# Second attention of a two-layer vision tower: scores before the projection, one normalising step instead of two, the residual sum behind the routing

### Which function is being tuned?

```python
# attention of layer 1; h: [128 images, 17 tokens, 128]
n1 = layernorm(h)
q, k, v = split(n1 @ qkv_w.T)                       # 8 heads of 16
scores = q @ k.T * scale
masked = where(allow, scores, -inf)                 # sparse mask: top 11 keys of 17, gated by image
h = h + (softmax(masked) @ v) @ proj_w.T + proj_b   # r
# mixture of layer 1, applied to z = layernorm(r)
z = layernorm(h)
u = layer_norm(z, ln_in_g, ln_in_b)                 # a second normalising, what routes and feeds the experts
gate = softmax((u @ router_w + router_b) / 0.7); top 2 of 16 experts
moe_out = mix of 2 experts(u) + 0.25 * shared(u)
out = h + z + moe_out + feed_forward(layer_norm(moe_out))
```

### Which lines change?

- TensorE: both tiles' scores of pair p come before the projection of p-2; before, the projection stood between them. The projection and the turning wait for the residual addition itself (`attention_added`).
- ScalarE: the heads of pair p-1 are taken at the end of step p, ahead of the exponential of p; before, they were taken one step later behind the norm. The norm of p-3 is one activation a tile, straight to u, in place of two; the negations of the means are gone from ScalarE.
- GpSimd: it negates the means and works out one scale and one shift for u (three small operations more, one fewer, each step).
- VectorE: the two operations that make the sparse keys (the second of them at L1602) come right behind the sums, ahead of the residual. The sum r + z is no longer made in each step; behind the routing and the shared expert it is made in 19 operations, one a tile, from a scale and a shift.

```diff
 # TensorE, each step p
         scores(p, 0)
-        project(p - 2)
         scores(p, 1)
+        project(p - 2)
 # TensorE, project and turn_out
+        pe.wait_ge(attention_added, p)                       # project(p), p > 0
-        pe.wait_ge(out_moments, min(p + 2, last + 1))
+        pe.wait_ge(attention_added, min(p + 2, last + 1))    # turn_out(p)
 # ScalarE, each step p
         norm_out(p - 3)
-        take_heads(p - 2)
         ...
-        negate_out(p - 2)
         take_probs(p - 1, 1)
         spread_keys(p + 2, HEADS // 2, HEADS)
+        take_heads(p - 1)
         exp(p)
 # ScalarE, norm_out
-        act.activation(z_of(p, g), R[t], ACT.Identity, bias=out_shift, scale=out_rs)
-        act.activation(Z[t], z_of(p, g), ACT.Copy, scale=out_rs2)
+        act.activation(Z[t], R[t], ACT.Identity, bias=u_shift, scale=u_scale)
 # GpSimd, norm_out
+        out_neg = out_mean * minus_one
-        pool.wait_ge(out_negated, p + 1)
-        out_shift = out_neg * out_rs
         out_rs2 = (out_ve2 + eps) ** -0.5
+        u_scale = out_rs * out_rs2
+        u_shift = out_neg * u_scale
 # VectorE, each step p
         sums(p - 1)
+        sparse_keys(p)
         residual(p - 2)
-        sparse_keys(p)
         drop_keys(p)
         shift(p)
-        add_normed(p - 3)      # R += z, then the logits
+        take_logits(p - 3)     # the logits alone
 # VectorE, behind the routing and the shared expert's sums
+    def add_normed():
+        z_scale = out_rs + 1.0
+        z_shift = out_neg * out_rs
+        for t in range(TILES[1]):
+            R[t] = R[t] * z_scale[t] + z_shift[t]
+    add_normed()
     experts(1)
```

More of the change, by code:

```diff
@@ L264, in vit_tower @@
         falling_i = sb("falling_i", [P, 16], I32)
-        mhalf = sb("mhalf", [P, 5])
+        mhalf, minus_one = sb("mhalf", [P, 5]), sb("minus_one", [P, 5])
         eps = sb("eps", [P, 5])
@@ L285, in vit_tower @@
         in_mv, out_mv = sb("in_mv", [TT, TILES[1], 2]), sb("out_mv", [TT, TILES[1], 2])
-        in_ve, in_rs, in_neg, in_shift, out_ve, out_rs, out_neg, out_shift, out_var, out_ve2, out_rs2, drop_gate = (
-            sb(n, [TT, TILES[1]]) for n in ("in_ve", "in_rs", "in_neg", "in_shift", "out_ve", "out_rs", "out_neg",
-                                            "out_shift", "out_var", "out_ve2", "out_rs2", "drop_gate"))
+        in_ve, in_rs, in_neg, in_shift, out_ve, out_rs, out_neg, out_var, out_ve2, out_rs2, u_scale, u_shift, z_scale, z_shift, drop_gate = (
+            sb(n, [TT, TILES[1]]) for n in ("in_ve", "in_rs", "in_neg", "in_shift", "out_ve", "out_rs", "out_neg", "out_var",
+                                            "out_ve2", "out_rs2", "u_scale", "u_shift", "z_scale", "z_shift", "drop_gate"))
         l3, e3 = sb("pattern_logits", [P, 3]), sb("pattern_weights", [P, 3])
@@ L319, in vit_tower @@
         qkv_ps, qkv0_sb = sem("qkv_ps"), sem("qkv0_sb")
-        in_moments, in_negated, in_rstd, in_xn, in_turned = (
-            sem(n) for n in ("in_moments", "in_negated", "in_rstd", "in_xn", "in_turned"))
+        in_moments, in_rstd, in_xn, in_turned = (
+            sem(n) for n in ("in_moments", "in_rstd", "in_xn", "in_turned"))
         in_xnT, in_bias, q_zeroed, pooled_sb, gate_cols = (
@@ L329, in vit_tower @@
             sem(n) for n in ("spread", "pT_ps", "pT_sb", "oT_ps", "own_inverted"))
[L330 to L333, removed]
+        oT_sb, v_zeroed, attention_added, out_moments, out_rstd = (
+            sem(n) for n in ("oT_sb", "v_zeroed", "attention_added", "out_moments", "out_rstd"))
+        u_sb, uT_ps, uT_sb, logit1_ps = (
+            sem(n) for n in ("u_sb", "uT_ps", "uT_sb", "logit1_ps"))
         shared_up, shared_hid, shared_y = (
@@ L466, in vit_tower @@
         xn_of = (xn, Rb)
[L468 to L472, removed]
         ff_xn, ff_xnT = (xn, Rb), (xnT[:, :, 0:TT], xnT_odd)
@@ L650, in _ @@
             seq.mark(pool.memset(mhalf[:], -0.5))
+            seq.mark(pool.memset(minus_one[:], -1.0))
             seq.mark(pool.memset(eps[:], EPS))
@@ L719, in norm_in @@
                     seq.step(pool.tensor_tensor(in_ve[:, at], in_mv[:, at, 1], eps[0:TT, 0:n], ALU.add))
+                    seq.mark(pool.tensor_tensor(in_neg[:, at], in_mv[:, at, 0], minus_one[0:TT, 0:n], ALU.mult))
                     seq.step(pool.tensor_tensor(in_rs[:, at], in_ve[:, at], mhalf[0:TT, 0:n], ALU.pow))
-                    pool.wait_ge(in_negated, c + 1)
                     pool.tensor_tensor(in_shift[:, at], in_neg[:, at], in_rs[:, at], ALU.mult).then_inc(in_rstd, 1)
@@ L751, in norm_out @@
                     seq.step(pool.tensor_tensor(out_var[:, at], out_mv[:, at, 1], out_rs[:, at], ALU.mult))
+                    seq.mark(pool.tensor_tensor(out_neg[:, at], out_mv[:, at, 0], minus_one[0:TT, 0:n], ALU.mult))
                     seq.step(pool.tensor_tensor(out_ve2[:, at], out_var[:, at], out_rs[:, at], ALU.mult))
-                    pool.wait_ge(out_negated, p + 1)
-                    seq.mark(pool.tensor_tensor(out_shift[:, at], out_neg[:, at], out_rs[:, at], ALU.mult))
                     seq.step(pool.tensor_tensor(out_ve2[:, at], out_ve2[:, at], eps[0:TT, 0:n], ALU.add))
-                    pool.tensor_tensor(out_rs2[:, at], out_ve2[:, at], mhalf[0:TT, 0:n], ALU.pow).then_inc(out_rstd, 1)
+                    seq.step(pool.tensor_tensor(out_rs2[:, at], out_ve2[:, at], mhalf[0:TT, 0:n], ALU.pow))
+                    seq.step(pool.tensor_tensor(u_scale[:, at], out_rs[:, at], out_rs2[:, at], ALU.mult))
+                    pool.tensor_tensor(u_shift[:, at], out_neg[:, at], u_scale[:, at], ALU.mult).then_inc(out_rstd, 1)
                 for c in range(len(CHUNKS)):
@@ L987, in project @@
                     pe.wait_ge(oT_sb, p + 1)
+                    if p:
+                        pe.wait_ge(attention_added, p)
                     if p >= 2:
@@ L1024, in attention1 @@
                         scores(p, 0)
-                    if 0 <= p - 2 <= last:
-                        project(p - 2)
                     if p <= last and DUOS[p][1] > 1:
@@ L1030, in attention1 @@
                         gates()
+                    if 0 <= p - 2 <= last:
+                        project(p - 2)
                     if p + 2 <= last:
@@ L1216, in attention1 @@
                 act.wait_ge(l1_loaded, 16 * 15)
[L1218 to L1221, removed]
                 def norm_in(c):
@@ L1278, in norm_out @@
                     act.wait_ge(out_rstd, p + 1)
[L1279 to L1294, removed]
+                    for t in range(t0, t0 + n):
+                        act.activation(Z[0:TT, t, :], R[0:TT, t, :], ACT.Identity,
+                                       bias=u_shift[:, t:t + 1], scale=u_scale[:, t:t + 1]).then_inc(u_sb, 1)
                 def take_heads(p):
@@ L1328, in attention1 @@
                 for c in range(len(CHUNKS)):
-                    negate_in(c)
                     if c:
@@ L1362, in attention1 @@
                         spread_keys(p + 2, HEADS // 2, HEADS)
+                    if 0 <= p - 1 <= last:
+                        take_heads(p - 1)
                     if p <= last:
@@ L1649, in residual @@
                     dve.wait_ge(in_bias, (t0 + n - 1) // G + 1)
-                    seq.step(dve.tensor_tensor(R[0:TT, t0:t0 + n, :], bank(7)[0:TT, 0:n * D]
-                                               .rearrange("p (g d) -> p g d", g=n), R[0:TT, t0:t0 + n, :], ALU.add))
+                    dve.tensor_tensor(R[0:TT, t0:t0 + n, :], bank(7)[0:TT, 0:n * D].rearrange("p (g d) -> p g d", g=n),
+                                      R[0:TT, t0:t0 + n, :], ALU.add).then_inc(attention_added, 1)
+                    dve.wait_ge(attention_added, p + 1)
                     for t in range(t0, t0 + n):
@@ L1657, in residual, with take_logits @@
                     ins.then_inc(out_moments, 1)
-                def add_normed(p):
+                def take_logits(p):
                     t0, n = DUOS[p]
-                    dve.wait_ge(u_sb, t0 + n)
-                    seq.mark(dve.tensor_tensor(R[0:TT, t0:t0 + n, :], R[0:TT, t0:t0 + n, :], z_pair(p)[:, 0:n, :], ALU.add))
                     dve.wait_ge(logit1_ps, p + 1)
-                    seq.sync()
                     dve.tensor_tensor(logits[0:TT, t0:t0 + n, :], bank(3)[0:TT, 256:256 + 16 * n].rearrange("p (g e) -> p g e", e=16),
@@ L1675, in attention1 @@
                         sums(p - 1)
+                    if p <= last:
+                        sparse_keys(p)
                     if 0 <= p - 2 <= last:
                         residual(p - 2)
-                    if p <= last:
-                        sparse_keys(p)
                     if p <= last:
@@ L1846, in _ @@
                                          ALU.mult, ALU.add).then_inc(shared_ready, 1)
+            def add_normed():
+                seq.mark(dve.tensor_scalar(z_scale[:], out_rs[:], 1.0, None, ALU.add))
+                seq.step(dve.tensor_tensor(z_shift[:], out_neg[:], out_rs[:], ALU.mult))
```

(5 more changed lines are left out.)

### What did one profiled run look like?

One profiled execution on the slowest core, in us unless ns is written; L12 is line 12 of the kernel. 1 busy time (PEld: TensorE's weight loads), 2 busy tenths in 40 slices (PEclk: granted clock), 3 DMA queues, 4 the chain that ended last, 5 costly groups with the idle time before them and its releaser, 6 DMA issues. The chain is left out here.

```text
span 684.9 us, 11793 instructions
## 1 busy us (share of the span) xinstructions
PE 417.0 (61%) x3268; PEld 359.9 (53%) x3269; DVE 324.9 (47%) x1078; ACT 248.7 (36%) x715; POOL 299.7 (44%) x399
## 2 busy tenths in 40 slices
PE   5960800039988825747587567380019999993497
PEld 5930600028888825535466456260019888883266
DVE  1698770014443339068677763670003444441961
ACT  0050300015566615626646724230005545451242
POOL 4287427754444424214453453167743444442210
PEclk9995555559999975568887965595559999997699
DMA  8996944112111222600000000101121122212301
GB/s 325 364 180 136 263 192 122 49 48 60 58 48 56 49 77 79 245 1 1 1 1 1 2 0 1 62 25 41 41 56 43 56 58 62 62 46 67 92 17 50
DMA packets 53290, 53.75 MB, mean 78 GB/s; under 512 B 10141, under 2 KB 48837, under 8 KB 52101
## 3 DMA queue, kind: packets, MB, share of 16 engines
q1 hardware_dynamic: 46853, 42.87, 22.0%
q0 software_dynamic: 6400, 10.42, 4.9%
HBM read 34.53 MB, written 18.73 MB: 78 GB/s over the span
## 5 line engine op out<-in xcount | busy, mean ns | idle before, releaser
L1378 ACT ACTIVATE scratch<-M,expert_b 128x128 f32<-128x128 f32 x360 | 101.5, 371 | 129.3 <-PE M L1066 129.2
L816 POOL DMA_INDIRECT expert_out<-scratch,rows_now x90 | 86.9, 965 | 90.4 <-DVE scratch L1820 80.3
L1066 PE MATMUL M<-scratch 128*128 128x128 f32 x720 | 102.8, 288 | 10.7 <-DVE scratch L1800 8.9
L1076 PE MATMUL PS<-region,scratch 128*128 x720 | 96.8, 278 | 10.9 <-ACT scratch L1378 9.5
L1066 PEld LDWEIGHTS M<-scratch 128*128 128x128 f32 x720 | 90.2, 197 | 20.0 <-issue 7.8
L1076 PEld LDWEIGHTS PS<-region,scratch 128*128 128x128 f32 x720 | 87.6, 192 | 13.5 <-issue 13.3
L792 POOL DMA_INDIRECT expert_in<-normed,choice x72 | 74.5, 1035 | 23.0 <-issue 21.5
L1059 PE MATMUL PS<-identity,scratch 128*128 128x128 f32 x90 | 14.8, 287 | 100.7 <-DMA scratch<-expert_in 100.7
L1059 PEld LDWEIGHTS PS<-identity,scratch 128*128 128x128 f32 x90 | 11.1, 148 | 101.2 <-DMA scratch<-expert_in 54.0
L738 POOL TENSOR_TENSOR scratch<-packed_heads,own_inverse 119x952 f32<-119x952 f32 x19 | 34.6, 1840 | 55.1 <-DVE own_inverse L1643 55.1
L1800 DVE COPY scratch<-region 128x512 f32 x90 | 41.6, 465 | 34.8 <-PE M L1066 29.4
(11 more groups left out here) (251 smaller groups left out, 827.7 us busy)
## 6 DMA issues: line engine op xcount, KB each, us to landing
region<-in_L_ffn_ew_dram SPq DMA_DIRECT2D x2, 4096.0 KB, 14.5
expert_in<-packed_heads SPq DMA_DIRECT2D x11, 516.0 KB, 11.7
scratch<-expert_in SPq DMA_DIRECT2D x22, 258.0 KB
region<-in_L_ffn_w_dram SPq DMA_DIRECT2D x2, 2048.0 KB, 23.7
region<-in_x_dram SPq DMA_DIRECT2D x2, 1920.0 KB, 16.0
region<-expert_out SPq DMA_DIRECT2D x8, 238.0 KB
scratch<-expert_out SPq DMA_DIRECT2D x8, 238.0 KB
expert_out<-scratch,rows_now POOLq DMA_INDIRECT x90, 2.2
```

The lines of the kernel that those rows point to most:

```text
L816: pool.indirect_dma_start(out=ys_dram, out_offset=bass.IndirectOffsetOnAxis(ap=rows_now[:, grp % 2, g:g + 1].bitcast(U32), axis=0), in_=ys ...
L1066: ins = pe.matmul(M[:, slot, P * c:P * (c + 1)], w1_now[:, slot % 2, P * c:P * (c + 1)], xsT[:, slot, :], start=True, stop=True)
L1076: ins = pe.matmul(y_bank[slot], hidT[:, slot, P * c:P * (c + 1)], W2[layer][:, bass.ds(expert, 1), c, :].rearrange("p a d -> p (a d)"), st ...
L1378: ins = act.activation(hidT[:, g, P * c:P * (c + 1)], M[:, g, P * c:P * (c + 1)], (ACT.Gelu, ACT.Silu)[layer], bias=B1[layer][:, bass.ds(e ...
```

### What were the times without the change?

| what | value |
| --- | --- |
| median of 3 runs | 686.94 us |
| profiled execution, its time and its span | 686.65 us, 684.9 us |
| TensorE matmul busy | 417.0 us (61%) |
| VectorE busy | 324.9 us (47%) |
| GpSimd busy | 299.7 us (44%) |
| ScalarE busy | 248.7 us (36%) |
| mean granted TensorE clock | 0.782 |
| two spreads of probabilities on GpSimd, 1.84 us each | once a step |
| first norm on ScalarE (L1284), second (L1289), two tiles each | 0.86 and 0.68 us a step |
| residual sum on VectorE (L1662) | 0.42 us a step |

### What was expected?

The prediction took the second attention's steps as bound by a loop through three engines. Savings of 8.4 us in six full steps, 1.5 in the others and 4 in the tail made about 14 us less: 673 us, range 667 to 680.

### What happened to the run time?

The kernel now needs 2.4% less time.

The kernel after takes 670.89 us (median of 4 runs, 669.31 to 671.01), before 687.09 us; the ratio is 0.9758, with an interval of 0.974 to 0.9776. That is 16.2 us less; the forecast was 14 less, within 667 to 680.

The account below looks back on a forecast made before the run.

Parts of the forecast that it names:

- The early heads and the early keys remove the wait: Second attention's steps: VectorE's 2 to 3 us idle for the projection should go; with the sum, about 3 us a step.
- the price of the early keys: Second attention: sparse keys right behind the sums meet the start of GpSimd's spread; 1.4 us charged in every step.
- The second key operation takes 1.80 instead of 0.44 us in every step: Second attention, L1602: right behind the sums it takes 1.80 us instead of 0.44; 1.4 us charged in every step.
- Up to 0.5 us a step, because the heads come ahead of the exponential, which the sum r + z no longer hides: Second attention: ScalarE fetches heads before the exponential, no longer hidden behind the sum; gives back up to 0.5 us.
- The forecast step of 11.6 us: Second attention: a step falls from 13.0 to about 11.6 us; six full steps give 8.4 us, the others 1.5 together.
- the sum's 0.42 us: Second attention, VectorE: the sum r + z, 0.42 us, leaves each step, within the gain of about 3 us a step.
- The tail: From the last sums to the last logits: 18 us falls to an estimated 14, so 4 us less.
- The 19 sums behind the routing: Behind the routing: about 6 us of sums fall where VectorE idles 47.6 us and cost nothing.
- The other side: Second attention: ScalarE and VectorE wait in turn, exponential 2 us late every step, kernel about 689 us; chance of slower 0.04.

### Why was the prediction right, and which of its steps were not?

The direction and the size held: 14 us less forecast, 16.2 measured (687.09 to 670.89 us).

**The main cause.** In all but the first steps of the second attention VectorE waited 2 to 3 us for the projection, because ScalarE fetched the heads only behind the exponential and the norm. The change took this wait away: VectorE's waits between 341 and 397 us fell from 13.9 to 2.0 us, and a step went from 13.0 to 11.2 us. With the early heads alone (and the wait of the projection for the residual addition that goes with them) the kernel took 666.15 us against 688.14, and a step took 10.3 us.

**What the prediction left out: the clock.** The steps that contained this wait were longer where TensorE's granted clock was lower. The kernel before took 11.9 us for a step at a granted clock of 1.00 (2.4 GHz) and 13.9 us at 0.77 (a mixture with 1.2 GHz); the matmuls of the projection alone took 1.13 us in the one and 2.06 in the other. The steps of the kernel after take 11.2 us at 1.00 and at 0.69 alike, since their wait for TensorE is gone. So against the one step before at the full clock the change is worth 0.7 of the 1.8 us; the rest goes with the lower clock in the others. The early heads alone compare in the same way: 10.3 us against 11.9 at the full clock.

**"The early heads and the early keys remove the wait": right, but it named two causes where either is enough.** The change makes both moves. Fetching the heads early makes the projection ready in time. Doing the keys first fills the time until a late projection is ready. With the heads put back late in the changed kernel it took 671.38 us, the same as with them early, and VectorE still never waited for the projection. With the residual put back ahead of the keys it took 663.6 us. So the price of the early keys, which the prediction entered as part of the bargain, bought next to nothing that the early heads had not bought already: with the residual first, one step of eight still waited for the projection, for 0.8 us. The third order, both tiles' scores ahead of the projection, was never tried alone. With it, the single norm and the residual first a regular step took 10.23 us, with the early heads alone 10.30.

**"The second key operation takes 1.80 instead of 0.44 us in every step": right in size, from a row that does not show it.** It took 1.82 us in every step. The row of 1.80 us that the prediction took for a key operation right behind the sums (318.30 us) is another case: the residual stood between, and it met the second spread:

```profile
315.82 0.28 DVE L1643 TENSOR_TENSOR own_inverse<-inverse,own_image 119x112 f32<-119x112 f32 x1
316.18 3.62 POOL L738 TENSOR_TENSOR scratch<-packed_heads,own_inverse 119x952 f32<-119x952 f32 x2 [6.39 <-DVE own_inverse L1643]
```

The two spreads cost such an operation the same, so the price was met, in part by luck. What the prediction didn't ask is what it takes when the residual goes first and doesn't wait: 0.71 us, and the step is 10.23 us instead of 11.18. The operation ends 0.3 us behind the spread in which it starts: started 0.3 us into one of 1.83 us it takes 1.82 us, 0.7 us into it 1.43, and 1.4 us into it 0.71. The Trainium skill, in the page SBUF — State Buffer, section "Who interferes with whom", says that a VectorE instruction with two SBUF inputs contends with a GpSimd instruction that reads SBUF, that their shared pair of ports is an exclusive lock, and that the order of issue decides which of the two blocks. The trace agrees: L1580 has two inputs in SBUF and ends at 343.31 us, the spread at 343.02, while L1579 just ahead of it, with one input in PSUM, takes 0.43 us beside the same spread.

**"Up to 0.5 us a step, because the heads come ahead of the exponential, which the sum r + z no longer hides": half wrong.** The heads cost nothing: they were fetched by 350.05 us, and ScalarE then idled 0.75 us before the exponential. The other half came: VectorE waited 0.39 us for the exponential in every step. But it had waited for it before too, 0.3 us a step on average, so the term is 0.1. The forecast step of 11.6 us was 11.2, because the waits that went (2.8 us for the projection, 0.2 for the scores) and the sum made 3.4 us and not about 3, and this term was 0.1 where the step of 11.6 allows it 0.2. So the attention's nine steps gave 12.8 us instead of 9.9.

**The sum r + z and the single norm.** The prediction put the sum's 0.42 us among what leaves the step. It brought about 0.1: with all three orders new but the sum and the double norm kept, most steps took 11.3 us, where the kernel after takes 11.2, as the wait for the exponential stands where the sum stood. With the old orders it is otherwise: with the single norm and the late sum alone a step at a granted clock of 0.80 to 0.87 took 12.4 us and without them 13.1, about the 0.68 us of the norm that is gone from ScalarE. The eight steps were only 1.3 us shorter in all, as more of them ran at a lower clock. That kernel took 679.47 us, 8.7 less than before; in its profiled execution, 6.8 us shorter, 3.0 came from the tail, 1.2 from the short step and 3.2 from the experts.

**The tail: right.** 14 us were forecast from the last sums to the last logits and 13.6 measured, against 18.0 before. With the early heads alone it is 14.4 us, with the single norm alone 15.0, so both parts act there. That this is because one engine's latency follows the other's is argued and not shown. The granted clock in the tail was 0.50 before and with the early heads, 0.58 after, and 0.71 with the single norm alone, so a part of the 3.0 us of the last may be the clock's.

**The 19 sums behind the routing: right.** They took 5.25 us where about 6 were estimated, and 40.56 us of idle VectorE were left behind them; from the last logits to the first expert operation it is 76.7 us in both kernels.

**The other side did not come.** It was that ScalarE and VectorE would wait for each other in turn. VectorE's only wait left in a step is 0.4 us, for the exponential.

**What no step foresaw.** In the profiled executions the time ahead of the first sums grew by 2.6 us and the experts' stage shrank by 2.9 us, and the two nearly cancel. The first varied between 305.6 and 309.7 us over the eight kernels, the kernel before having the shortest. In the kernel after, 3.6 us of delay had arisen by 240 us, in the first layer, whose code is unchanged; between 150 and 250 us the granted clock was 0.95, and 0.98 before. The second has a pattern: 104.5 to 105.0 us in all five kernels with the single norm, 107.6 to 108.7 us in the three with the double one, though the experts' code is the same. The trace tells where: over this stage TensorE waits 7.1 us, in 12 waits, for VectorE's copies of the experts' weights (L1800) before, and 1.9 us, in 2 waits, after; the granted clock is 0.97 and 0.96. Why these copies fall differently stays open, and with it the cause of these 2.9 us.

### What carries over to other kernels?

When a change makes two moves against one wait, price each alone: either may be enough, and the second may bring only its cost. Here fetching the heads early gave 22 us alone, and 16 together with its companions. In an in-order pipeline, look at what GpSimd runs when a VectorE operation with two SBUF inputs comes up: put operations that read PSUM or have one input into that stretch, and look for a stall that is avoided at one operation at the next one of its kind, where 1.60 of the 1.82 us turned up here.

Shortening an operation inside a loop of engines moves the step only if it shortens what is waited for last: the sum of 0.42 us that left VectorE brought 0.1, as a wait stood in its place. And compare steps at the same granted clock: a step that waits for TensorE took from 11.9 to 13.9 us here, and one that does not took 11.2 at every clock.

### What did the runs show of the hardware?

- A VectorE operation of 0.44 us with two inputs in SBUF took 1.82, 1.43, 0.71 or 0.44 us by the moment at which it started against a GpSimd operation of 1.83 us, and with the first operation out of the way another one took 1.60 us. It can be held by the second of two spreads as well as by the first (1.65 us, when it started at 381.60 against spreads of 379.33 to 382.95).
- GpSimd pays too, and less, when VectorE's operation comes in between two spreads: the pair then took 3.82 us, the second spread 2.03 instead of 1.83. When the operation ended behind the second spread, or none was beside them, the pair took 3.62.
- A step whose last wait is for TensorE followed the granted clock (11.9 us at 1.00, 13.9 at 0.77), and a step without such a wait did not (11.2 us at 0.69 and at 1.00; with the early heads alone 10.3 at 0.67 and at 1.00).
- The 19 sums on VectorE, 5.25 us with one SBUF input each, ran beside GpSimd's issuing of the scatters, and this kept its pace: 1.08 us each, one every 1.38 us, as in the stretch without the sums.
- The experts' stage, code unchanged, took about 3 us less in every kernel with the single norm. Its inputs are normed every 9.05 us before and every 8.66 us after, as the two timelines show.

Before:

```profile
538.32 0.81 DVE L1794 TENSOR_SCALAR scratch<-PS,in_norm 128x512 f32<-128x512 f32 x1
...
547.37 0.81 DVE L1794 TENSOR_SCALAR scratch<-PS,in_norm 128x512 f32<-128x512 f32 x1
```

After:

```profile
541.25 0.79 DVE L1770 TENSOR_SCALAR scratch<-PS,in_norm 128x512 f32<-128x512 f32 x1
549.91 0.79 DVE L1770 TENSOR_SCALAR scratch<-PS,in_norm 128x512 f32<-128x512 f32 x1
```
